# First attention's beginning: GpSimd's order, first taps on ScalarE, ten filler matmuls

## What was changed

GpSimd convolves parts 0 and 1 of the second entry ahead of the first entry's keys, and part 2 ahead of its deltas. The first tap (with the bias) of parts 1 to 3 of the first entry goes from VectorE to ScalarE, which signals each part; VectorE waits for that signal and does the other two taps. The filler has 10 matmuls in place of 16.

```diff
@@ TensorE, front
                     sum_tau_delta(w, j)
-                    keep_busy(pe, mem, twins[1].ring_bank[1], 16)
+                    keep_busy(pe, mem, twins[1].ring_bank[1], 10)
                     for t in (1, 0):
                         turn_queries(w, j, t)
@@ ScalarE
+                def first_taps(u, part):
+                    for c in (2 * part, 2 * part + 1):
+                        ins = act.activation(u.dw_v[:, c, :], u.xp[:, (c // 2) % 2, 0:S], ACT.Identity,
+                                             bias=mem.cols[:, dwb + c:dwb + c + 1],
+                                             scale=mem.cols[:, dwc + TAPS * c:dwc + TAPS * c + 1])
+                    ins.then_inc(sig["first_tapped"], 1)
+
                 def front(w, j, v):
...
                     for u in twins:
                         pad_x(u, j)
+                    for part in range(1, 4):
+                        first_taps(w, part)
                     act.wait_ge(sig["first_convolved"], 3)
                     gelu(w, j)
@@ GpSimd, front
                     convolve(w, j, 0, first=True)
                     for part in range(4):
                         convolve(twins[1], j, part)
-                        if part == 0:
+                        if part == 1:
                             high_keys(w, j)
+                        if part == 2:
                             stack_deltas(w, j)
                     order.restart()
@@ VectorE, convolve_first
                     dve.wait_ge(u["x_pad_ready"], i.now)
-                    for k in range(TAPS):
+                    dve.wait_ge(sig["first_tapped"], part)
+                    for k in range(1, TAPS):
                         for c in groups:
                             w = mem.cols[:, dwc + TAPS * c + k:dwc + TAPS * c + k + 1]
                             x, out = u.xp[:, (c // 2) % 2, k:k + S], u.dw_v[:, c, :]
-                            if k == 0:
-                                ins = dve.tensor_scalar(out, x, w, mem.cols[:, dwb + c:dwb + c + 1], ALU.mult, ALU.add)
-                            else:
-                                ins = dve.scalar_tensor_tensor(out=out, in0=x, scalar=w, in1=out, op0=ALU.mult,
-                                                               op1=ALU.add)
+                            ins = dve.scalar_tensor_tensor(out=out, in0=x, scalar=w, in1=out, op0=ALU.mult, op1=ALU.add)
                         order.step(ins)
                         order.wait()
                     dve.sem_inc(sig["first_convolved"], 1)
```

## The computation

```python
Q = linear(cat(q_in, conv1d(q_in, convq_w, convq_b, (1, 1))), qproj_w, qproj_b)   # heads of 16
K = linear(cat(k_in, conv1d(k_in, convk_w, convk_b, (1, 1))), kproj_w, kproj_b)
V = linear(x, Wv_w, Wv_b)
tau   = sigmoid(conv1d(gelu(conv1d(x_conv, tau1_w, tau1_b, (1, 1), groups=D)), tau2_w, tau2_b, (0, 0)))
delta = sigmoid(conv1d(gelu(conv1d(x_conv, del1_w, del1_b, (1, 1), groups=D)), del2_w, del2_b, (0, 0)))
scores = einsum('bhqd,bhkd->bhqk', Q, K) / sqrt(DK)
scores = scores * tau[..., None] + delta[:, :, None, :]
out = linear(softmax(scores) @ V, out_w, out_b)
...
x = x + attention(layernorm(x))            # then five more sublayers
```

## The kernel as it stood

| | before |
|---|---|
| time, median of 3 runs | 2361.9 us |
| profiled execution | 2363.06 us, span 2361.3 us |
| TensorE (PE) busy, whole span | 2109.1 us, 89% |
| VectorE (DVE) busy | 1517.3 us, 64% |
| ScalarE (ACT) busy | 1272.4 us, 54% |
| GpSimd (POOL) busy | 1085.5 us, 46% |
| TensorE busy from 95.8 to 103.6 us | 2.52 us of 7.80 |
| TensorE busy from 160 to 400 us | 237.08 us of 240 |

### One profiled run, no edit

The page is one execution under the profiler, slowest core; times in us unless marked ns, Lnnn a source line. Parts: engine busy times, 40 slices in busy tenths (PEclk is TensorE's granted clock), DMA queues, the critical chain, the costliest instruction groups (busy, mean ns, idle before and its releaser), DMA issues. The chain is left out here.

```text
span 2361.3 us, 47616 instructions
## 1 busy us (share of the span) xinstructions
PE 2109.1 (89%) x17566; PEld 1476.8 (63%) x17598; DVE 1517.3 (64%) x2983; ACT 1272.4 (54%) x2058; POOL 1085.5 (46%) x1260
## 2 busy tenths in 40 slices
PE   6799999996985699979999989944999999999998
PEld 5466666664663488746666658832676676676675
DVE  5677777775996655547888746676555555555553
ACT  2366676653442355636666645443655655645643
POOL 2788888841220222136665223302455355355353
PEclk9899999997997799999999999966999999999999
DMA  5000000000002233211111000042345345345332
GB/s 230 1 2 1 0 0 0 0 1 7 9 7 72 99 133 137 84 43 33 27 27 27 1 17 16 11 143 95 91 110 110 74 109 111 73 109 111 73 83 28
DMA packets 66920, 136.03 MB, mean 58 GB/s; under 512 B 11200, under 2 KB 52368, under 8 KB 59920
## 3 DMA queue, kind: packets, MB, share of 16 engines
q1 hardware_dynamic: 37264, 87.65, 10.7%
q0 software_dynamic: 29568, 47.21, 10.0%
HBM read 100.22 MB, written 34.60 MB: 57 GB/s over the span
## 5 line engine op out<-in xcount | busy, mean ns | idle before, releaser
L3406 ACT ACTIVATE f_h<-bank,f_b 128x512 f32<-128x512 f32 x256 | 176.2, 688 | 275.3 <-PE bank L176 268.6
L176 PE MATMUL ring<-f_w2hi,f_hidhi 128*128 128x256 f16 x1024 | 280.0, 273 | 6.1 <-DVE f_hidlo L3449 3.8
L3449 DVE TENSOR_TENSOR f_hidlo<-f_h,f_hidhi 128x512 f16<-128x512 f32 x256 | 177.2, 693 | 167.2 <-ACT f_hidhi L3407 166.8
L176 PE MATMUL ring<-f_w2lo,f_hidhi 128*128 128x256 f16 x1024 | 279.9, 273 | 0.0
L176 PE MATMUL ring<-f_w2hi,f_hidlo 128*128 128x256 f16 x1024 | 279.8, 273 | 0.0
L3506 POOL DMA_INDIRECT out<-f_y,f_to_row x128 | 201.9, 1577 | 97.0 <-DVE f_y L3464 51.2
L176 PE MATMUL bank<-f_xthi,f_w1hi 128*128 128x512 f16 x512 | 194.1, 379 | 0.3 <-DVE f_xtlo L3427 0.3
L176 PE MATMUL bank<-f_xtlo,f_w1hi 128*128 128x512 f16 x512 | 194.0, 379 | 0.0
L176 PE MATMUL bank<-f_xthi,f_w1lo 128*128 128x512 f16 x512 | 194.0, 379 | 0.0
L3407 ACT ACTIVATE f_hidhi<-bank,f_b 128x512 f16<-128x512 f32 x256 | 174.4, 681 | 0.0
L3491 POOL DMA_INDIRECT f_xg<-tokens,f_from_row x128 | 148.8, 1162 | 47.9 <-issue 34.5
(11 more groups left out here) (626 smaller groups left out, 5992.9 us busy)
## 6 DMA issues: line engine op xcount, KB each, us to landing
f_raw<-in_e_w SPq DMA_DIRECT2D x32, 1024.0 KB, 5.4
c_raw<-in_e_w SPq DMA_DIRECT2D x16, 1024.0 KB, 5.6
slots_out<-c_y SPq DMA_DIRECT2D x40, 128.0 KB, 4.1
x<-in_x SPq DMA_DIRECT2D x1, 4096.0 KB
tokens<-c_xn SPq DMA_DIRECT2D x16, 256.0 KB, 2.6
tokens<-f_xn SPq DMA_DIRECT2D x16, 256.0 KB, 2.6
out<-x SPq DMA_DIRECT2D x1, 4096.0 KB, 15.2
wb<-in_wb SPq DMA_DIRECT2D x1, 3096.0 KB, 31.6
```

The lines of the kernel that those rows point to most:

```text
L176: mm = pe.matmul(out, left[a], right[b], start=first and n == 0, stop=last and n == 2)
L3406: act.activation(h32[n % 4][:, :], src, ACT.Gelu_apprx_tanh, bias=bias).then_inc(sig["h_full"], 1)
L3449: dve.tensor_tensor(hid_v[1][:, it, at], h32[n % 4][:, :], hid_v[0][:, it, at], ALU.subtract).then_inc(sig["h_lo"], 1)
```

## Timing with the edit

New time over old: 0.998, so close to no change.

| | before | after |
|---|---|---|
| median time | 2361.51 us (10 runs, 2359.47 to 2363.31) | 2355.92 us (10 runs, 2354.07 to 2361.68) |
| ratio to before, 95% interval | | 0.998 [0.9971, 0.9988] |
| profiled execution: time, span | 2363.06 us, 2361.3 us | 2354.62 us, 2352.8 us |
| TensorE starts `tau_delta` of the second entry | 101.08 us | 97.35 us |
| TensorE turns the first entry's weighed values, in the second half step | 124.95 us | 117.69 us |

The change gains 5.6 us in the medians, 0.2%; by the interval of the ratio the gain lies between 2.8 and 6.8 us. In the two profiled executions the first attention as a whole ends 7.7 us earlier, and all but 0.45 us of that is there by the beginning of the second half step.

A forecast was written before the change was run, and what follows sets the result against it. TensorE was taken to bound the stage once under way, waiting twice at its beginning for Gelu outputs behind a convolution. Front 2, wait 5.3 and clock 1.5 sum to 8.8 us, so 2353 us, 8 in 10 between 2349.5 and 2357.

The forecast's parts named there:

- 5.3 us of waiting gone: First half step: TensorE's longer wait, at `tau_delta` of the second entry for the second Gelu, goes entirely; 5.3 us.
- 2 us of an earlier front: Stage's beginning: keys' transposes, at 85.99 us before, follow deltas stacked near 84.0 us; gain about 2 us, not more.
- 1.5 us of clock: The 21 us behind the long wait: TensorE's clock, 0.91 before, should stay high without that wait; about 1.5 us.
- GpSimd's convolution ends near 90.4 us: Second entry's convolution: parts fill GpSimd's gaps of 3.2 and 5.4 us, so it ends some 8.6 us earlier.
- the shorter filler is worth nothing by itself: Filler ahead of the transposes: ten matmuls should end before the deltas, so removing the others gains nothing by itself.
- the order on GpSimd carries the gain and the taps on ScalarE do little: First attention: convolution parts fill GpSimd's gaps; ScalarE taps shorten the first Gelu by a few us, little reaching the end.
- The strongest way to the other side: Into the first half step: less filler and the deltas' wait leave half clock, costing 16 us, 2369 us; slower: chance 0.03.

## Review

### Why the prediction was right in direction and too high in its gain

The prediction was 2353 us, a gain of 8.8 us made of 5.3 us of waiting gone, 2 us of an earlier front and 1.5 us of clock. Measured were 2355.92 us, a gain of 5.6 us; 2355.92 lies in its range of 2349.5 to 2357 us, but the 8.8 us lie outside the interval of the gain, 2.8 to 6.8 us. Its chance of 0.86 was for a gain of over 0.2%; the interval, 0.12 to 0.29%, lies on both sides of that.

The main cause of the gain: in the kernel before, TensorE stood still for 5.3 us in the first half step, since `tau_delta` of the second entry, which stands between two `rows` steps of the first entry's scores, waited for the Gelu behind a convolution that GpSimd ended at 99.04 us, having waited 3.2 us for the first entry's keys and 5.4 us for its deltas. With the change GpSimd does convolution parts in those gaps and ends at 91.10 us, and `tau_delta` starts at 97.35 us instead of 101.08 us; with the clock kept behind it, the second half step comes 7.3 us earlier.

- That the wait of 5.3 us goes entirely was right: TensorE no longer waits for the second entry's Gelu at all. That GpSimd's convolution ends near 90.4 us was close, 91.10 us.
- The step that failed is the 2 us of the earlier front. It was reckoned from the deltas being stacked near 84.0 us, without a loss on TensorE behind that. They were done at 85.6 us, so the keys were turned at 85.69 us instead of 85.99; 1.0 us of the delay is part 2 of the convolution, which took 6.65 us where part 1 took 5.65 us, its first operation beside VectorE's stacking (1.61 us instead of 0.55 us). And in two waits of 4.5 us, for the queries and for the deltas, TensorE's granted clock fell to half (0.50 from 80 to 88 us), so the way from the keys' transposes to `rows` 6 took 11.3 us instead of 9.4 us; with filler matmuls that covered both waits the clock stayed at 1.00 and it took 9.2 us. `rows` 6 started at 97.03 us, where it had started at 95.35 us. The front term was not a gain of 2 us but a loss of 1.7 us, and `tau_delta` now waits for TensorE's own rows. With the deltas stacked right behind the keys, nothing else changed, `tau_delta` started at 93.38 us and the kernel took 2350.99 us: this one position of a small copy cost the change 4.9 us.
- The clock term was too small. From the start of `tau_delta` to the second half step it took 23.9 us before and 20.3 us after, 3.5 us less, not 1.5 us: TensorE was busy 18.34 us there instead of 21.21 us, at a granted clock of 1.00 instead of 0.87, and waited 0.7 us less. So 3.7 us of an earlier `tau_delta` and 3.5 us behind it make 7.3 us, where 8.8 was summed. Of the two errors, one of 3.6 us in the paths' start and one of 2.0 us in the clock, the second hid part of the first; that the time came this near is to that extent luck.
- The remaining 1.7 us between these 7.3 us, which are read from one execution of each kernel, and the median gain of 5.6 us are within the spread of the runs. Three of the ten runs of the changed kernel took 2359.5 to 2361.7 us at a mean granted clock of 0.951, the other seven 2354.1 to 2356.5 us at 0.953. Where in the execution those three lost it is not shown.
- That the shorter filler is worth nothing by itself was right: the kernel before with a filler of 10 took 2362.69 us (2361.51 us with 16), the changed kernel with a filler of 16 took 2356.41 us (2355.92 us with 10).
- That the order on GpSimd carries the gain and the taps on ScalarE do little was right only in this combination. Either was enough: with the taps put back on VectorE the kernel took 2355.30 us, with GpSimd's old order and the taps kept 2357.06 us. The two close the same gaps from two sides, and do not add here. The taps paid only with the deltas stacked early: 2350.99 us with them, 2354.19 us without.
- The strongest way to the other side, that half clock into the first half step costs 16 us and gives 2369 us, was real in kind: the clock did fall there. (By its own words, half of 18.5 us and as much before at twice the time, it comes to 18.5 us, not 16.) A filler that covered both waits brought `tau_delta` forward by 1.9 us, so the clock's fall took that much ahead of it and not 16 us, since the clock rose again from 92 us on.

On the clock, the Trainium skill, page "TensorE: Matmul & The Clock Gate", section "Part 1: The HAM clock gate", says that the half rate is the default state and that activity releases it. The trace agrees in kind: behind the two idle stretches the keys' transposes took 1.86 us, and 1.05 us where fillers had covered them.

### What to carry to other kernels

Where a step waits for two chains, reckon both with all that the change puts into them: work moved into one engine's gap delays whatever that engine owes the other chain, here a copy of under 1 us behind 6.6 us of convolution. Put the small thing that others wait for first, then the long work that fills the gap. A filler is counted in matmuls but ends in time, and it takes about twice as long at half clock (10 matmuls took 2.32 us in one version here and 4.43 us in another), so it is best sized from the profile of the version it stands in: 30 took 6.6 us in one version and 9.2 us in another.

### What the runs showed of the hardware

- VectorE and GpSimd hold each other up. VectorE's two multiplications that scale the queries took 0.77 us with GpSimd's old order, where GpSimd ran one cast of 0.48 us beside them, and 2.78 us in the changed kernel, where GpSimd's two-input additions of part 1 run at that moment:

```profile
74.37 0.77 DVE L1087 SCALAR_TENSOR_TENSOR a_qs<-a_qf,a_td 128x256 f32<-128x256 f32 x2
```

```profile
74.06 2.78 DVE L1088 SCALAR_TENSOR_TENSOR a_qs<-a_qf,a_td 128x256 f32<-128x256 f32 x2
...
73.90 1.26 POOL L1024 TENSOR_TENSOR a_tap<-a_tap 128x512 f32<-128x512 f32 x1
75.24 1.32 POOL L1027 TENSOR_TENSOR a_dw<-a_dw,a_tap 128x512 f32<-128x512 f32 x1
...
77.91 1.61 POOL L1019 TENSOR_SCALAR a_dw<-x_pad,cols 128x256 f32<-128x256 f32 x1
...
80.42 0.55 POOL L1019 TENSOR_SCALAR a_dw<-x_pad,cols 128x256 f32<-128x256 f32 x1
```

  The first line is of the kernel with GpSimd's old order, the others of the changed kernel. The Trainium skill, page "SBUF — State Buffer", section "SBUF: two separate sides", says that the two share a pair of ports that one of them holds for a whole instruction, VectorE when it has two inputs in SBUF and GpSimd reads there as well. The trace agrees: 2.0 us more beside two additions of 1.26 and 1.32 us. The other way round, GpSimd's first tap of part 2 took 1.61 us in the changed kernel, from 77.91 us on, beside VectorE's subtractions that stack the keys and the queries (77.95 to 79.26 us); its next of the same form took 0.55 us.
- A clock held in one stretch can fall in the next. With filler matmuls over both of TensorE's waits it ran at 1.00 until 104 us and then at 0.79 from 104 to 112 us; in the changed kernel, which had been at half clock until about 92 us, the same steps ran at 1.00. What decides that, no run here tells.
